# The other core's tiles turned by DMA transposes instead of TensorE transposes

## The chip, the cores and the metric

The kernel runs on the eight cores of one Trainium2 chip, one program with different inputs. The metric is the device time of the slowest core in microseconds (us). A verdict of faster or slower between two kernels is given from 2%.

## The reference, cut to what matters

One transformer layer in which attention and the feed-forward part both start from the same normalised input; batch 4, 2048 tokens, width 2048, 16 query heads of 128 that share one key head and one value head, hidden width 8192:

```python
xn = _layernorm(x, axis=-1)
q = (xn @ Wq).reshape(B, T, 16, 128); k = xn @ Wk; v = xn @ Wv
scores = einsum('bihd,bjd->bhij', q, k) / sqrt(128), causal
attn_out = softmax(scores) @ v, heads joined, @ Wo + bo
ffn_out = (silu(xn @ w_gate.T) * (xn @ w_up.T)) @ w_down.T
return x + attn_out + ffn_out
```

## The kernel before, in words

**Cut over cores.** Two cores share a batch element. Each owns every second token (8 tiles of 128, `x_own`) and computes their output rows. Keys and values are needed for all 2048 tokens, so each core also normalises the 8 tiles of the other core (`x_oth`, tiles t = 8 to 15) and computes keys and values from them; nothing passes between cores.

**Phases on TensorE.** The work is a list of phases. A slot is one group of 16 matmuls of 128x512 (L487) into one of four PSUM banks (`ring`): a quarter of 128 hidden units x 512 tokens of gate (g) or up (u), or one head's queries (q). Slots 0 to 15 make hidden block 0; then comes `back("down", 0)`, 128 matmuls (L538) whose 32 results VectorE adds into `y_sb` (L776). Slots 16 to 31 make hidden block 1, then down 1, then slots 32 to 39 the queries of heads 0 to 3; from slot 40 on, scores, softmax and the product with the values are laid between the slots. Other transfers: GpSimd loads weights (L351 gate, up and q; L359 down and Wo) in the order of a list of events, each released by `p_ring`, TensorE's count of finished groups. ScalarE makes the tanh of a gate (L620), VectorE the two products behind it (L723 for a gate, L727 for an up).

**The other core's tiles before.** For tile t = 8+i these things happen, written out by slot number:
- SyncE (SP) loads the tile into one half of `probsT` (`x_st`, L318); from tile 10 on it first waits until ScalarE has normalised tile t-2 (`a_xn`).
- At slot 14+2i (`NORM_IN`) VectorE makes the tile's statistics (`moments`, L698 to L703), GpSimd the power -0.5 (L364), VectorE the shift (L707); ScalarE writes the normalised tile in bf16, 128 tokens x 2048, to `xn_nat` (`normalise`, L589), one of two halves of `probs`.
- At the start of slot 16+2i (`OTH_AT`) TensorE transposes its 16 blocks of 128x128 (`transposes`, L417): 8 into PSUM tile `turn`, 8 into `avps`. VectorE copies `turn` (L711) and ScalarE `avps` (L594) into `xnT_oth`, one of two quarters of `qaT`.
- Behind the 16 matmuls of slot 16+2i TensorE runs `keys_values`: 16 matmuls of 128x128 for the keys (L435), 16 for the values (L439), into `score2`; ScalarE copies them out (L601, L603).

In slots 13 and 15 `own_keys_values` makes the keys and values of the core's own tiles (L448, L455). Own tiles are normalised and transposed by the same functions in slots 0 to 11. The engines run their lists in order: on ScalarE and VectorE slot j's part begins with the work behind the group of slot j-1 (`after_slot(j - 1)`), then the copies out of PSUM, then the normalisation. DMA transposes exist already, further on: after each softmax SP turns the probabilities (L326), at most 1024 columns each, from 287.5 us on. From there a sub-unit with tk of 0, 1, 2, 3 has 256, 512, 768, 1024 columns; from tk = 4 a unit has one of 1024 and one with the rest. The seventh issue (311.3 us) and the eighth (314.8) have 1024 columns, and so have the two at 400.8 and 403.0.

Of the kernel before, what the change touches and what calls it, by code (L numbers as in the profile page):

```python
# [18 lines left out]
NT = 8  # L19
# [17 lines left out]
OTH_AT = {16 + 2 * i: NT + i for i in range(NT)}  # L37
OWN_KV_AT = {13: 0, 15: 1}

NORM_IN = {14 + 2 * i: NT + i for i in range(NT)}  # L40


PAIR_QUARTER = [0, 1, 2, 3, 0, 2, 0, 2]
# [125 lines left out]
def build_nc():  # L169
    nc = bass.Bass("TRN2", target_bir_lowering=False)  # L170
    C = Counts()

    x_own_d = nc.dram_tensor("x_own", [TO, D], F32, kind="ExternalInput").ap()
    x_oth_d = nc.dram_tensor("x_oth", [TO, D], F32, kind="ExternalInput").ap()
# [11 lines left out]
    with contextlib.ExitStack() as ctx:  # L186
# [6 lines left out]
        def sem(name):  # L193
            return ctx.enter_context(nc.semaphore(name))
# [27 lines left out]
        xn_nat = [probs[:, i * 2048:(i + 1) * 2048] for i in range(2)]  # L222
# [40 lines left out]
        def x_tile(t):  # L263
            return y_sb[:, t * 2048:(t + 1) * 2048] if t < NT else x_st[t % 2]

        def xnT_tile(t):
            if t < NT:
                return xnT.rearrange("p (dc t) -> p dc t", dc=16)[:, :, t * 128:(t + 1) * 128]
            return xnT_oth[t % 2].rearrange("p (dc t) -> p dc t", dc=16)
# [12 lines left out]
        d_own = [sem(f"d_own{t}") for t in range(NT)]  # L282
        d_oth = [sem("d_oth0"), sem("d_oth1")]
        d_gu = [sem(f"d_gu{i}") for i in range(N_CHUNK)]
        d_wd, d_out = sem("d_wd"), sem("d_out")

        g_half, g_rstd, v_bo = sem("g_half"), sem("g_rstd"), sem("v_bo")
# [2 lines left out]
        p_k, p_v, a_k, a_v = sem("p_k"), sem("p_v"), sem("a_k"), sem("a_v")  # L290
# [9 lines left out]
        def turned(E, sub):  # L300
            E.wait_ge(d_pt[sub.n % N_PROB], 16 * (sub.n // N_PROB + 1))

        def x_landed(E, t):
            if t < NT:
                E.wait_ge(d_own[t], 16)
            else:
                E.wait_ge(d_oth[t % 2], 16 * ((t - NT) // 2 + 1))

        def sync_program(E):
            for t in range(NT):  # L310
                if t >= 4:
                    E.wait_ge(d_gu[3 + (t - 4) // 2 * 2], 16)
                E.dma_start(out=x_tile(t), in_=x_own_d[t * 128:(t + 1) * 128, :]).then_inc(d_own[t], 16)
            E.wait_ge(d_wkv, 16)
            for t in range(NT, 2 * NT):
                if t >= NT + 2:
                    E.wait_ge(a_xn, t - 1)
                E.dma_start(out=x_tile(t), in_=x_oth_d[(t - NT) * 128:(t - NT + 1) * 128, :]).then_inc(d_oth[t % 2], 16)  # L318
            for sub in C.subs:
                E.wait_ge(v_scale, sub.n + 1)  # L320

                if sub.pair >= PAIR_BACK[sub.tk]:
                    E.wait_ge(p_av, sub.pair - PAIR_BACK[sub.tk] + 1)
                n = sub.cols // 128
                j0 = sub.key0 // 128
                E.dma_start_transpose(out=pair_T(sub.pair)[:, j0:j0 + n, sub.hh, :],  # L326
                                      in_=prob(sub)).then_inc(d_pt[sub.n % N_PROB], 16)
            E.wait_ge(p_av, len(C.pair_of))
            E.dma_start(out=bo_sb, in_=bo_d).then_inc(d_bo, 16)
            y_cols = y_d.rearrange("(tt p) c -> p tt c", p=128)  # L330
            y_done = y_sb[:, :].rearrange("p (tt c) -> p tt c", tt=NT)
            for es in range(3):
                E.wait_ge(v_ring, C.freed[C.k_tile["down", 15, NT - 1, es]][1])
                E.dma_start(out=y_cols[:, :, es * 512:(es + 1) * 512],
                            in_=y_done[:, :, es * 512:(es + 1) * 512]).then_inc(d_out, 16)
            for tt in range(NT):
                E.wait_ge(v_ring, C.freed[C.k_tile["down", 15, tt, 3]][1])
                E.dma_start(out=y_cols[:, tt, 1536:2048], in_=y_done[:, tt, 1536:2048]).then_inc(d_out, 16)
            E.wait_ge(d_out, 16 * (NT + 3))
# [61 lines left out]
        def tensor_program(E):  # L401
# [6 lines left out]
            def transposes(t):  # L408
                E.wait_ge(a_xn, t + 1)
                if t == 0:  # L410
                    E.wait_ge(d_const, 32)
                for half in range(2):
                    if t:
                        E.wait_ge(a_xnt if half else v_xnt, t)
                    for q8 in range(8):
                        dc = half * 8 + q8
                        mm = E.transpose(turn2[half][:, q8 * 128:(q8 + 1) * 128],  # L417
                                         xn_nat[t % 2][:, dc * 128:(dc + 1) * 128], id_sb[:, :])
                    mm.then_inc(p_xnt, 1)
# [8 lines left out]
            def keys_values(j):  # L428
                kv_free(C.kv_n[j])
                t = OTH_AT[j]  # L430
                E.wait_ge(v_xnt, t + 1)
                E.wait_ge(a_xnt, t + 1)
                src = xnT_tile(t)
                for dc in range(DC):
                    mm = E.matmul(score2[:, 0:128], wkv_sb[:, dc * 128:(dc + 1) * 128], src[:, dc, :],  # L435
                                  start=(dc == 0), stop=(dc == DC - 1))
                mm.then_inc(p_k, 1)
                for dc in range(DC):
                    mm = E.matmul(score2[:, 512:640], src[:, dc, :],  # L439
                                  wkv_sb[:, 2048 + dc * 128: 2048 + (dc + 1) * 128],  # L440
                                  start=(dc == 0), stop=(dc == DC - 1))
                mm.then_inc(p_v, 1)
# [63 lines left out]
            def attend(pair):  # L506
                for sub in C.subs_of[pair]:
                    turned(E, sub)
                if pair:
                    E.wait_ge(a_av, pair)  # L510
                else:
                    E.wait_ge(a_xnt, 16)
                n = 2 * (C.pair_of[pair].tk + 1)
                for jt in range(n):
                    mm = E.matmul(avps[:, 0:256], v_sb[:, jt * 128:(jt + 1) * 128],  # L515
                                  pair_T(pair)[:, jt, :, :], start=(jt == 0), stop=(jt == n - 1))
                mm.then_inc(p_av, 1)
# [23 lines left out]

            def slot(j):
                burst(j)
                if j in OTH_AT:
                    transposes(OTH_AT[j])
                group(j)
                if j in OTH_AT:
                    keys_values(j)
                if j in OWN_KV_AT:
                    own_keys_values(j)  # L550
# [33 lines left out]
        def scalar_program(E):  # L584
            def normalise(t):
                E.wait_ge(v_nmr, t + 1)
                if t >= 2:
                    E.wait_ge(p_xnt, 2 * (t - 2) + 2)
                E.activation(xn_nat[t % 2], x_tile(t), AF.Identity,  # L589
                             bias=ln(t, 29), scale=ln(t, 28)).then_inc(a_xn, 1)  # L590

            def xnt_out(t):
                E.wait_ge(p_xnt, 2 * t + 2)
                E.copy(xnT_tile(t)[:, 8:16, :],  # L594
                       turn2[1].rearrange("p (dc t) -> p dc t", dc=8)).then_inc(a_xnt, 1)
# [83 lines left out]
            for n in [4] + [len(what) for kind, what in C.phases[2:] if kind == "slots"]:  # L679
                for i in range(n):  # L680
                    if i:
                        after_slot(j - 1)
                    if j in OTH_AT:
                        xnt_out(OTH_AT[j])
                    if j in NORM_IN:
                        normalise(NORM_IN[j])
                    if j in C.score_at:
                        exps(C.score_at[j])
                    if j in C.av_at:
                        av_out(C.av_at[j])  # L690
                    j += 1
                after_slot(j - 1)

        def vector_program(E):
# [14 lines left out]
            def xnt_out(t):  # L709
                E.wait_ge(p_xnt, 2 * t + 1)  # L710
                E.tensor_copy(xnT_tile(t)[:, 0:8, :],  # L711
                              turn2[0].rearrange("p (dc t) -> p dc t", dc=8)).then_inc(v_xnt, 1)
# [106 lines left out]
            for kind, what in [("slots", range(4))] + C.phases[1:]:  # L819
                if kind != "slots":  # L820
                    back(kind, what)
                    continue
                for i in range(len(what)):
                    if j in C.score_at:
                        row_max(C.score_at[j])
                    if i:
                        after_slot(j - 1)
                    if j in OTH_AT:
                        xnt_out(OTH_AT[j])
                    if j in NORM_IN:  # L830
                        moments(NORM_IN[j])
                        shift(NORM_IN[j])
                    j += 1
                after_slot(j - 1)
# [81 lines left out]
```

## Time and profile before

| | |
|---|---|
| runs of the kernel before | 1775.27, 1775.71, 2131.59 us; median 1775.71 |
| the profiled execution | 1775.88 us |
| its spans, eight cores | 1769.6 to 1774.3 us (core 4 the longest) |
| TensorE busy, of core 4's span | 1730.6 us |
| DMA queue of GpSimd (q0) | 118.50 MB, 41.5% of 16 engines' span |
| DMA queue of SP (q1) | 63.99 MB, 16.9% |

The span is from the first to the last instruction of a core; the execution's own time has a little around it. Times in the trace are counted from the start of core 4's span. PE is TensorE, PEld its weight loads, DVE VectorE, ACT ScalarE, POOL GpSimd, SP SyncE; a q behind a name is the engine's sequencer. L487 is line 487 of the kernel before. A landing is the time from issuing a DMA to its last completion count.

### The profile page before, as it was taken

The page shows a single profiled execution, that of the slowest core. Times are in us where ns is not written, and L with a number is a line of the kernel's source. Part 1 is how long each engine was busy: PE and PEld are TensorE (multiplying, and loading weights), DVE is VectorE, ACT ScalarE, POOL GpSimd, SP SyncE. Part 2 cuts the span into 40 slices and gives each one's busy share as a digit, 9 for nine tenths or more (in the row PEclk, how much of TensorE's full clock was granted, in tenths as well). Part 3 has the DMA queues.
Part 4 walks back from the last instruction along what each step waited for, and adds up shares of the span by engine and source line. Part 5 has one row for each costly group of instructions (what it writes and reads, how often), then busy time and mean ns, then how long its engine had stood idle before and what let it go on. Part 6 is the DMA issues. An engine that isn't in the chain of part 4 may idle for free.

```text
span 1774.3 us, 25888 instructions; the slowest of 8 cores (1769.6 to 1774.3 us)
## 1 busy us (share of the span) xinstructions
PE 1730.6 (98%) x8816; PEld 840.2 (47%) x8816; DVE 1027.4 (58%) x1864; ACT 370.2 (21%) x726; POOL 128.9 (7%) x246
## 2 busy tenths in 40 slices
PE   4899999999999999999999999999999999999998
PEld 3455644444444444444444444444444444444443
DVE  3436453666656677457667565577666735554725
ACT  3312302222142211331221314311213110000000
POOL 1101100000000000001000010000000000000100
PEclk9899999999999999999999999999999999999999
DMA  9377464656756566468357574676556655533605
GB/s 219 93 157 151 115 100 64 110 101 97 113 100 103 98 113 102 72 111 140 65 91 115 89 125 71 114 117 99 83 97 94 112 103 95 95 63 57 105 15 189
DMA packets 193134, 184.25 MB, mean 104 GB/s; under 512 B 157808, under 2 KB 157936, under 8 KB 190704
## 3 DMA queue, kind: packets, MB, share of 16 engines
q0 software_dynamic: 32400, 118.50, 41.5%
q1 hardware_dynamic: 160320, 63.99, 16.9%
q8 instruction: 76, 1.25, 0.3%
q14 instruction: 50, 0.41, 0.1%
q10 hardware_dynamic: 288, 0.10, 0.0%
HBM read 254.90 MB, written 8.39 MB: 148 GB/s over the span
## 4 chain that ended last, share of the span: by engine, by line
PE 96%; DVE 1%; ACT 1%; issue 1%; DMA 0%; POOL 0%; DVEq 0%; ACTq 0%; POOLq 0%
PE ring L487 54%; PE ring L538 31%; PE score L502 4%; PE avps L515 4%; PE ring L472 1%; ACT probs L589 1%; PE turn L417 1%; PE avps L417 0%; DVE ln_st L698 0%; PE score L439 0%; PE score L455 0%; PE score L435 0%; DMA y_sb<-x_own 0%; PE score L448 0%; DVE stats L742 0%
## 5 line engine op out<-in xcount | busy, mean ns | idle before, releaser
L487 PE MATMUL ring<-xnT,gu_ring 128*128 128x512 bf16 x4528 | 1013.4, 379 | 0.0
L487 PEld LDWEIGHTS ring<-xnT,gu_ring 128*128 128x128 bf16 x4528 | 442.0, 98 | 513.4 <-issue 1.4
L776 DVE TENSOR_TENSOR y_sb<-y_sb,ring 128x512 f32<-128x512 f32 x640 | 436.1, 687 | 107.6 <-PE ring L538 106.0
L538 PE MATMUL ring<-wd_sb,hact 128*128 128x512 bf16 x2048 | 444.8, 379 | 0.6 <-DVE y_sb L776 0.6
L538 PEld LDWEIGHTS ring<-wd_sb,hact 128*128 128x128 bf16 x2048 | 200.2, 98 | 242.5 <-issue 1.5
L639 ACT ACTIVATE probs<-score,stats 128x1024 bf16<-128x1024 f32 (+2 forms) x192 | 171.8, 895 | 589.9 <-DVE stats L739 589.9
L739 DVE TENSOR_REDUCE stats<-score 128x1 f32<-128x1024 f32 (+3 forms) x128 | 131.0, 1024 | 128.3 <-PE score L502 121.5
L736 DVE TENSOR_TENSOR score<-score,mask_sb 128x256 f32<-128x256 f32 x128 | 55.4, 433 | 197.7 <-PE score L502 197.7
L620 ACT ACTIVATE gated<-ring 128x512 f32<-128x512 f32 x128 | 76.3, 596 | 423.2 <-PE ring L487 411.5
L723 DVE SCALAR_TENSOR_TENSOR gated<-gated,ring 128x512 f32<-128x512 f32 x128 | 87.4, 683 | 130.1 <-ACT gated L620 130.1
L727 DVE SCALAR_TENSOR_TENSOR hact<-gated,ring 128x512 bf16<-128x512 f32 x128 | 87.6, 684 | 99.5 <-PE ring L487 97.1
L538 PE MATMUL ring<-wd_sb,qaT 128*128 128x512 bf16 x512 | 111.2, 379 | 0.0
L502 PE MATMUL score<-kT,qaT 128*128 128x512 bf16 (+1 forms) x320 | 93.5, 357 | 1.9 <-ACT probs L639 1.9
L351 POOL DMA_DIRECT2D gu_ring<-wg_l x64 | 34.2, 535 | 656.8 <-PE ring L487 583.9
L538 PEld LDWEIGHTS ring<-wd_sb,qaT 128*128 128x128 bf16 x512 | 50.0, 98 | 60.5
L515 PE MATMUL avps<-probsT,v_sb 128*128 128x256 bf16 x576 | 73.3, 272 | 0.1
L515 PEld LDWEIGHTS avps<-probsT,v_sb 128*128 128x128 bf16 x576 | 56.0, 98 | 16.8 <-issue 3.3
L742 DVE TENSOR_REDUCE stats<-score 128x1 f32<-128x256 f32 (+3 forms) x64 | 52.8, 825 | 6.6
L359 POOL DMA_DIRECT2D wd_sb<-wd_l x64 | 33.9, 531 | 292.9 <-PE ring L538 292.9
L502 PEld LDWEIGHTS score<-kT,qaT 128*128 128x128 bf16 x320 | 30.0, 98 | 43.6 <-issue 11.0
L351 POOL DMA_DIRECT2D gu_ring<-wu_l x64 | 34.0, 531 | 221.3 <-PE ring L487 177.4
L638 ACT ACTIVATE stats<-stats 128x1 f32<-128x1 f32 x64 | 18.9, 295 | 135.0 <-DVE stats L744 135.0
(52 smaller groups left out, 521.1 us busy)
## 6 DMA issues: line engine op xcount, KB each, us to landing
gu_ring<-wg_l POOLq DMA_DIRECT2D x64, 512.0 KB, 7.6
gu_ring<-wu_l POOLq DMA_DIRECT2D x64, 512.0 KB, 7.3
wd_sb<-wd_l POOLq DMA_DIRECT2D x64, 512.0 KB, 7.5
y_sb<-x_own SPq DMA_DIRECT2D x8, 1024.0 KB, 13.6
probsT<-x_oth SPq DMA_DIRECT2D x8, 1024.0 KB, 6.6
gu_ring<-wq_l POOLq DMA_DIRECT2D x16, 512.0 KB, 6.9
wd_sb<-wo_l POOLq DMA_DIRECT2D x16, 512.0 KB, 7.5
y<-y_sb SPq DMA_DIRECT2D x3, 2048.0 KB, 6.9
```

Of the source, the lines that this page charges most:

```text
L351: E.dma_start(out=gu_ring[:, n % N_CHUNK * 2048:(n % N_CHUNK + 1) * 2048], in_=chunk_src[n]).then_inc(d_gu[n % N_CHUNK], 16)
L487: mm = E.matmul(out, w[:, dc * 128:(dc + 1) * 128], xnT[:, dc * 1024 + th * 512: dc * 1024 + (th + 1) * 512], start=(dc == 0), stop=(dc == ...
L502: mm = E.matmul(score2[:, lo:hi], qa(sub.head, sub.tk), kT[:, sub.key0 + lo: sub.key0 + hi], start=True, stop=True)
L515: mm = E.matmul(avps[:, 0:256], v_sb[:, jt * 128:(jt + 1) * 128], pair_T(pair)[:, jt, :, :], start=(jt == 0), stop=(jt == n - 1))
L538: mm = E.matmul(out, lhs, wd_sb[:, es * 2048 + i * 512: es * 2048 + (i + 1) * 512], start=(i == 0), stop=(i == 3))
L620: E.activation(gated[:, (n - 1) % 2 * 512:((n - 1) % 2 + 1) * 512], ring[k % N_RING], AF.Tanh, scale=0.5).then_inc(a_tanh, 1)
L639: E.activation(prob(sub), score2[:, 0:sub.cols], AF.Exp, bias=negm(sub), accum_out=zsum(sub)).then_inc(a_exp, 1)
L723: E.scalar_tensor_tensor(buf, buf, 1.0, ring[k % N_RING], ALU.add, ALU.mult).then_inc(v_ring, 1)
L727: E.scalar_tensor_tensor(hact[:, hq * 1024 + th * 512: hq * 1024 + (th + 1) * 512], buf, 0.5, ring[k % N_RING], ALU.mult, ALU.mult).then_i ...
L736: E.tensor_add(diagonal, diagonal, mask_sb[:, :]).then_inc(v_mask, 1)
L739: E.reduce_max(negm(sub), score2[:, 0:sub.cols], axis=AX.X, negate=True).then_inc(v_max, 1)
L776: E.tensor_add(ysl, ysl, ring[k % N_RING]).then_inc(v_ring, 1)
```

## The change

For tiles 8 to 15 the transposes on TensorE, and the copies out of PSUM on VectorE and ScalarE, are taken out. In their place SP issues one DMA transpose per tile, `xn_nat` (128 x 2048) to `xnT_oth`, with two new semaphores `d_xt`. SP's loop now goes by tile t: wait until t is normalised, load tile t+2 (tiles 8 and 9 are loaded ahead of the loop), from tile 10 on wait for the values of tile t-2 (`p_v`, since their source is overwritten), transpose t. `keys_values` waits for the transpose of its tile, and `normalise` from tile 10 on for that of tile t-2. The normalisation moves one slot ahead, from 14+2i to 13+2i, on VectorE, GpSimd and ScalarE. `attend` waits for 8 copies into xnT rather than 16.

```diff
-NORM_IN = {14 + 2 * i: NT + i for i in range(NT)}
+NORM_IN = {13 + 2 * i: NT + i for i in range(NT)}
...
+        def oth_turned(E, t):
+            E.wait_ge(d_xt[t % 2], 16 * ((t - NT) // 2 + 1))
...
             E.wait_ge(d_wkv, 16)
-            for t in range(NT, 2 * NT):
+            def load_oth(t):
+                E.dma_start(out=x_tile(t), in_=x_oth_d[(t - NT) * 128:(t - NT + 1) * 128, :]).then_inc(d_oth[t % 2], 16)
+
+            load_oth(NT)
+            load_oth(NT + 1)
+            for j, t in OTH_AT.items():
+                E.wait_ge(a_xn, t + 1)
+                if t + 2 < 2 * NT:
+                    load_oth(t + 2)
                 if t >= NT + 2:
-                    E.wait_ge(a_xn, t - 1)
-                E.dma_start(out=x_tile(t), in_=x_oth_d[(t - NT) * 128:(t - NT + 1) * 128, :]).then_inc(d_oth[t % 2], 16)
+                    E.wait_ge(p_v, C.kv_n[j - 4])
+                E.dma_start_transpose(out=xnT_tile(t), in_=xn_nat[t % 2]).then_inc(d_xt[t % 2], 16)
...
                 t = OTH_AT[j]
-                E.wait_ge(v_xnt, t + 1)
-                E.wait_ge(a_xnt, t + 1)
+                oth_turned(E, t)
...
                 else:
-                    E.wait_ge(a_xnt, 16)
+                    E.wait_ge(a_xnt, NT)
...
                 burst(j)
-                if j in OTH_AT:
-                    transposes(OTH_AT[j])
                 group(j)
...
                 E.wait_ge(v_nmr, t + 1)
-                if t >= 2:
+                if t >= NT + 2:
+                    oth_turned(E, t - 2)
+                elif t >= 2:
                     E.wait_ge(p_xnt, 2 * (t - 2) + 2)
...
-                    if j in OTH_AT:
-                        xnt_out(OTH_AT[j])
                     if j in NORM_IN:
                         normalise(NORM_IN[j])
...
-                    if j in OTH_AT:
-                        xnt_out(OTH_AT[j])
                     if j in NORM_IN:
                         moments(NORM_IN[j])
```

## Rows read from the trace of the kernel before

**Rows 1.** The page: head, and busy time (share of the span) by engine

```profile
span 1774.3 us, 25888 instructions; the slowest of 8 cores (1769.6 to 1774.3 us)
...
PE 1730.6 (98%) x8816; PEld 840.2 (47%) x8816; DVE 1027.4 (58%) x1864; ACT 370.2 (21%) x726; POOL 128.9 (7%) x246
```

**Rows 2.** The page, part 4: shares of the chain that ended last, by line

```profile
PE ring L487 54%; PE ring L538 31%; PE score L502 4%; PE avps L515 4%; PE ring L472 1%; ACT probs L589 1%; PE turn L417 1%; PE avps L417 0%; DVE ln_st L698 0%; PE score L439 0%; PE score L455 0%; PE score L435 0%; DMA y_sb<-x_own 0%; PE score L448 0%; DVE stats L742 0%
```

**Rows 3.** Spans and mean granted TensorE clock of two cores

```profile
core 4: 1774.3 us, clock 0.994
core 5: 1773.3 us, clock 0.994
```

**Rows 4.** Chain in order of time, 149 to 160 us: start us, us, what

```profile
149.72 0.45 PE turn L417 x8
150.17 0.45 PE avps L417 x8
150.62 3.45 PE ring L487 x16
154.07 0.89 PE score L435 x16
...
159.31 0.45 PE turn L417 x8
```

**Rows 5.** Windows, 149.56 to 226.25: length; PE, PEld, DVE, ACT, POOL busy; clock; DMA share, GB/s

```profile
149.56:226.25 76.69, 76.69 (x641) 46.49 (x640) 36.85 (x74) 29.85 (x39) 6.72 (x12) 1.00 0.53 124
```

**Rows 6.** Groups of instructions, 149.5 to 226.3 us: busy us, mean ns | idle

```profile
L723 DVE SCALAR_TENSOR_TENSOR gated<-gated,ring 128x512 f32<-128x512 f32 x8 | 5.5, 688 | 17.1 <-ACT gated L620 17.1
...
L417 PE MATMUL turn<-id_sb,probs 128*128 128x128 bf16 x64 | 4.9, 219 | 0.0
...
L620 ACT ACTIVATE gated<-ring 128x512 f32<-128x512 f32 x8 | 4.7, 586 | 4.8 <-PE ring L487 4.8
```

**Rows 7.** Timeline of VectorE, then ScalarE, 150 to 158 us: start, us, instruction

```profile
151.04 2.46 DVE L698 BATCH_NORM_STATS2 ln_st<-probsT 128x6 f32<-128x512 f32 x4
...
154.95 0.21 DVE L707 TENSOR_SCALAR ln_st<-ln_st 128x1 f32<-128x1 f32 x1 [0.82 <-POOL ln_st L364]
...
155.31 2.09 ACT L589 ACTIVATE probs<-probsT,ln_st 128x2048 bf16<-128x2048 f32 x1 [3.59 <-DVE ln_st L707]
```

**Rows 8.** Line L318, loads issued at 89.6 and 89.9, at 157.5, at 167.8 us

```profile
DMA to landing us min/median/max: 12.5/15.2/18.0
...
DMA to landing us min/median/max: 8.1/8.1/8.1
...
DMA to landing us min/median/max: 6.2/6.2/6.2
```

**Rows 9.** Line L326: all issues; then the one at 287.5, 311.3, 314.8 us

```profile
L326 SPq DMA_TRANSPOSE probsT<-probs x192: 1167/1232/3697, 287.5 to 1434.3; - x192
...
DMA to landing us min/median/max: 2.3/3.5/9.4
...
DMA to landing us min/median/max: 2.4/2.4/2.4
...
DMA to landing us min/median/max: 3.2/3.2/3.2
...
DMA to landing us min/median/max: 6.1/6.1/6.1
```

**Rows 10.** Windows: two transposes of 1024 columns; one x_oth load; one weight load

```profile
400.80:406.20 5.40, 4.93 (x23) 2.08 (x22) 3.09 (x6) 1.39 (x3) 0.53 (x1) 1.00 0.63 100
165.00:175.00 10.00, 10.00 (x89) 6.18 (x87) 5.16 (x11) 3.89 (x5) 0.70 (x2) 1.00 0.31 107
207.00:217.00 10.00, 10.00 (x88) 6.15 (x86) 4.98 (x10) 3.93 (x6) 1.13 (x2) 1.00 0.32 54
```

**Rows 11.** Landings: wq load issued at 188.6 us (L351), wd load at 150.3 (L359)

```profile
DMA to landing us min/median/max: 8.0/8.0/8.0
...
DMA to landing us min/median/max: 13.5/13.5/13.5
```

More of the change, by code:

```diff
@@ L284, in build_nc @@
         d_gu = [sem(f"d_gu{i}") for i in range(N_CHUNK)]
+        d_xt = [sem("d_xt0"), sem("d_xt1")]
         d_wd, d_out = sem("d_wd"), sem("d_out")
```

## The prediction, made before the kernel was run

> **What bounds the kernel now.** I read the page's head first: TensorE is busy for 1730.6 of 1774.3 us, and no other engine is over 58% [rows 1]. The chain of waits says the same: 54% of it is the matmuls of L487 and 31% those of L538, all TensorE's; the TensorE transposes (turn, avps, L417) are 1% and less [rows 2]. Core 4 sets the time with a span of 1774.3 us at a clock of 0.994; the execution took 1775.88 us, 1.6 more than that span, and stands 0.2 over the median of 1775.71. Core 5 is 1.0 us shorter at the same clock [rows 3]. Next I read the stretch that the change touches, slots 16 to 31, 149.56 to 226.25 us. TensorE is busy there for 76.69 of 76.69 us at full clock, VectorE for half, ScalarE for 40%, the DMA engines for 0.53 [rows 5]. So whatever TensorE no longer does there comes off the end one for one, if nothing makes it wait; and a wait counts in full.
>
> **What is removed.** In the chain each even slot begins with two pieces of eight transposes, 0.45 us each, and the next such piece starts 9.59 us later (149.72 to 159.31) [rows 4]. The group lines have 64 transposes into turn in the stretch, 219 ns each with overlap; the same number goes into avps [rows 6]. Eight tiles x 0.90 = 7.2 us go. The 16 copies out of PSUM (VectorE L711, ScalarE L594) go too, worth nothing on the path: both engines have idle time there [rows 5], and the one who waited for the copies was keys_values, a whole group (3.45 us) later. Without the transposes two slots take 2 x 3.45 + 2 x 0.89 = 8.7 us.
>
> **What is added: a chain that must be done in time.** For tile t, keys_values at slot 16+2i (i = t-8) now waits for a DMA. What stands ahead of it: slot 13+2i's statistics on VectorE, the power on GpSimd and L707, 155.16 - 151.04 = 4.1 us; 0.15 to the start of L589 and 2.1 us in it [rows 7]; then SP wakes, issues the load of x_oth tile t+2 (0.33 us) and only behind it the transpose. The wait for p_v in front of the transpose is for a keys_values that ended before slot 13+2i began, so it is free.
>
> The load: 6.2 us to landing undisturbed (issued 167.8), 8.1 while down 0's weights still stream (issued 157.5) [rows 8]; a wd load issued at 150.3 took 13.5, to 163.8 [rows 11].
>
> The transpose of 2048 columns isn't in the trace. 256 columns land in 2.4 us, 1024 in 3.2 alone and in 6.1 with a weight load in flight; issuing takes 1.2 us whatever the size [rows 9]. Two of 1024 columns are 2048: 0.63 x 5.4 = 3.4 us of all 16 DMA engines. A load of x_oth is 0.31 x 10 = 3.1, a weight load 0.32 x 10 = 3.2 [rows 10]. Does it run beside the load ahead of it in SP's queue, or behind? The nearest row is the first pair of x_oth loads, issued 0.4 us apart: they land after 12.5 and 18.0 us [rows 8], one behind the other. So I take load + 3.4. Bounds: 0 beyond the load if it slips in beside it (4.9 alone, less than the load's 6.2); above, 12.2, twice the 1024 columns that met a weight load.
>
> The Trainium skill, "DMA: Bandwidth & Descriptors", section "Queues, rings and completion order", says that each DMA engine takes a queue's descriptors in ring order and goes round between queues by packet; by that rule, the 12.5 and 18.0 agree, and a transpose waits for the load of its own queue and shares with GpSimd's. Its section "Latency and other measured facts" has 261 GB/s for a DMA transpose with a strided middle dimension. By an estimate from that page 512 KB would take 2.0 us, and the sum would be that of the first rival below; the windows say 3.4 us here, and the measurement decides.
>
> **Walk through the slots (core 4).** Slot 16 starts at 149.7, 17 at 154.9, 19 at 163.6, 20 at 167.1. VectorE starts the statistics once slot j-1's gate is out (tanh 0.6 on ScalarE, 0.7 on VectorE [rows 6]).
> - Tile 8 (slot 13) and 9 (slot 15) are turned before or during down 0, more than 20 us early. VectorE's 4.1 us in slot 15 come before the last hact (L727); down 0 wants that only after 4 tiles of its output, at 125.5, and it comes near 118. Cost 0.
> - Tile 10: statistics from 154.5, normalised at 160.9, load issued at 161.0, lands 167.2, plus 0.5 for the rest of down 0's weights, transpose +3.4 = 171.1. Due 170.5. Late 0.6.
> - Tile 11: statistics 163.0 (the gate of slot 17 waits on ScalarE for L589), normalised 169.4, load 175.7, turned 179.1. Due 171.1 + 1.8 + 2 x 3.45 = 179.8. In time by 0.7: a stall at one tile gives its length to the next.
> - Tile 12: 171.8, 178.1, 184.4, 187.8; due 179.8 + 8.7 = 188.5. In time by 0.7.
> - Tile 13: 180.6, normalised 186.9. GpSimd issued the first wq load at slot 24's start, 185.0. Weight load, load and transpose are 3.2 + 3.1 + 3.4 = 9.7 us of the DMA engines, from about 188: 198. Before, such a meeting let the wq load land after 8.0 us [rows 11]. Due 197.2. Late about 1.2 with a little lost in mixing.
> - Tiles 14 and 15 have no load ahead; with a wq load beside them they land some 8 us after L589, against the 9.5 or more that are left. Cost 0.
>
> Behind TensorE's wait the next group is queued, and behind that the slots of all engines; nothing later catches up. In the other direction ScalarE's L589 waits for the transpose two tiles back, which has landed 5 us or more before. SP has nothing else to do before its softmax transposes at 287.5. All loads of GpSimd are released by TensorE's own count, so they move with it.
>
> **Sum.** -7.2 + 0.6 + 1.2 = -5.4: 1775.9 - 5.4 = 1770.5 us.
>
> **Rivals.**
> 1. All hidden: the transpose overlaps the load or streams faster, nothing is late: 1775.9 - 7.2 = 1768.7. For it: I am only 0.6 late at tile 10, and core 5's span shows that not every core is as slow. Against: core 4 sets the time, and four tiles are within about 1 us of their due time.
> 2. Slower than before: the transpose becomes the pace. Tile t's slot 13+2i starts when tile t-2's keys_values ends; from there 6.1 us to the end of L589, 6.2 for the load and x for the transpose, then 1.8 for keys_values: two tiles take 14.1 + x, against 19.2 before. It decides from x = 5.1. With x = 7.5 (transpose packets shared with other traffic at half speed) tiles 10 to 13 cost 2 x 2.4 = 4.8, the first two and the last two still give 1.8 each, the wq meeting costs 1.2: +2.4, 1778.3. At the upper bound of 12.2 it is 2 x 7.1 + 0.9 - 1.8 = +13.3, 1789.2. For it: 1024 columns took 6.1 beside a weight load. Against: 3.2 alone, and weights come only once in 8.7 us from slot 24 on.
> 3. In between, x from 4 to 5: tiles 10 to 13 keep almost nothing of their gain, about 1774.
> 4. Blocks one after another. If each 128-column block cost what an issue costs, 16 x 1.23 = 19.7 us, two tiles with a load take 33.8 and two without 27.6: 2 x 14.6 + 8.4 - 1.8 = +35.8, 1811.7 us, 2.0% slower. Against: 1024 columns, 8 blocks, land 0.8 us after 256 columns would [rows 9]. The Trainium skill, "VectorE: DVE Perf Modes", section "The three transpose paths", gives a DMA transpose of one 128x128 block 1309 ns against TensorE's 390, and its rules prefer TensorE where PSUM will do. By that figure the estimate for 16 blocks is 20.9 us.
>
> The change not doing what it says could only be that TensorE still waits for the removed copies; the counts of a_xnt drop from 16 to 8 where attend waits, so no.
>
> **How the numbers follow.** Forecast 1770.5 (1769.4 to 1772.5) 45%; rival 1 27%; rival 3 15%; rival 2 11%; rival 4 2%. The range takes in rival 1 with 0.7 below it, rival 3, and rival 2 up to x = 7.5: 1768 to 1778. No case that I hold likely moves more than 2% (35.5 us), which is about what a measurement of this kernel can tell from no change; what could be gained is at most 0.4%. Faster 1%, within 2% 97%, slower 2%.
>
> **What would show it.** Right: 64 instructions fewer in each of turn and avps, no transposes after tile 7; two slots every 8.7 us; short waits of TensorE in keys_values (L435's matmuls, or their weight loads) for a DMA at tile 10 and 13, about 2 us together; DMA_TRANSPOSE issued right behind each L318 load, landing 3 to 4 us after it. Wrong: a wait at every second tile (rival 2), none (rival 1), transposes landing over 5 us after the load. The time itself would be wrong outside 1768 to 1778.

## The result and the profile after

The changed kernel took 1788.43 us, median of 6 runs (1784.69 to 2087.64), against 1776.67 us for the kernel before beside it: a ratio of 1.0068 with an interval of 1.0057 to 1.0080. The forecast was 1770.5 with a range up to 1778.0: outside, and on the wrong side. The difference is clear of its interval but below the 2% from which this document calls a kernel slower. (The 2087.64 is an execution with a lower clock on one die; the ratios, and the medians and ranges of the experiments, leave such executions out.) The profiled execution took 1784.69 us.

The page of the kernel after, head, engines and queues:

```profile
span 1783.1 us, 25584 instructions; the slowest of 8 cores (1770.4 to 1783.1 us)
...
PE 1724.1 (97%) x8688; PEld 833.9 (47%) x8688; DVE 1022.4 (57%) x1856; ACT 362.6 (20%) x718; POOL 128.3 (7%) x246
...
q0 software_dynamic: 32400, 118.50, 39.6%
q1 hardware_dynamic: 176960, 68.18, 19.8%
```

Against [rows 1] there are 128 matmuls fewer, as many as were to go, and TensorE is busy for 6.5 us less, though the span grew by 8.8. So time is lost in waiting. SP's queue carries 4.19 MB and 16,640 packets more (160,320 before): eight transposes of 512 KB, some 2080 packets each. Next the cores, in the view of spans and clocks:

```profile
core 0: 1773.8 us, clock 0.992
core 1: 1779.9 us, clock 0.990
core 2: 1772.9 us, clock 0.992
core 3: 1783.1 us, clock 0.991
core 4: 1783.1 us, clock 0.990
core 5: 1771.0 us, clock 0.993
core 6: 1770.4 us, clock 0.993
```

Before, the spans lay within 1769.6 to 1774.3; now cores 1, 3 and 4 stand apart and have the lowest clocks. TensorE's waits, 150 to 240 us, of cores 3, 0 and 6 in turn (in all, times, longest):

```profile
PE score L446 <- DMA qaT<-probs: 14.4, 1, 14.4
...
PE score L446 <- DMA qaT<-probs: 6.4, 1, 6.4
...
PE score L446 <- DMA qaT<-probs: 4.0, 1, 4.0
```

L446 is the first matmul of `keys_values`, and each core waits there for a transpose. These are two different events. The first comes early in the stretch: core 3 waits at tile 10, and cores 1, 4 and 5 already at tile 9, for 14.9, 12.1 and 5.6 us. The second is at tile 13, where cores 0, 2, 6 and 7 wait 6.4, 6.0, 4.0 and 3.9 us, and cores 4 and 5 wait 4.6 and 1.9 more. The chain in time of core 3:

```profile
159.64 2.10 ACT probs L600
...
161.81 0.33 SPq L320
...
162.23 23.38 DMA qaT<-probs
185.61 0.14 issue
185.74 1.86 PE score L446 x16
187.61 1.71 PE score L450 x16
189.31 7.14 PE ring L498 x32
196.46 0.89 PE score L446 x16
```

Tile 10 is normalised by 161.74, and its load (L320) and transpose are issued at once, as forecast. But the transpose lands after 23.38 us where the forecast had load + 3.4 = 9.6. And the wait costs more than its length: the 16 matmuls of L446 take 1.86 us where a tile later they take 0.89. The windows of core 3 show why (TensorE's granted clock is the third figure from the end; the last two are DMA share and GB/s):

```profile
132.00:140.00 8.00, 8.00 (x39) 3.63 (x38) 6.42 (x10) 0.00 (x0) 1.58 (x3) 1.00 1.34 49
176.00:185.70 9.70, 0.00 (x0) 0.00 (x0) 1.81 (x5) 0.00 (x0) 0.55 (x1) 0.50 1.26 142
185.75:189.65 3.90, 3.90 (x34) 3.62 (x35) 0.00 (x0) 0.51 (x3) 0.00 (x0) 0.50 1.01 305
```

TensorE had nothing to do from 171.3 us on. At 176.0, inside the wait, the granted clock falls to 0.50 of full speed, the 1.2 GHz level, and stays there for 13.7 us: 9.7 of them are still wait, and in the last 3.9 TensorE works at half speed. The first window is the other find: the DMA engines have a share of 1.34 (the times of packets are added up, also where they overlap) and move only 49 GB/s. Core 0 in the same window, then core 3 of the kernel before:

```profile
132.00:140.00 8.00, 7.95 (x38) 3.64 (x38) 6.42 (x10) 0.00 (x0) 1.59 (x3) 1.00 1.02 184
```

```profile
132.00:140.00 8.00, 8.00 (x39) 3.64 (x38) 6.41 (x10) 0.00 (x0) 1.85 (x4) 1.00 1.02 161
```

What is in flight there is tile 9's transpose. Line L330 (the transposes): tile 9's, issued at 120.6 us on core 3 and at 120.0 on core 1, where TensorE's wait is for this very transpose; then core 0's of tile 9 at 119.3 and of tile 13 at 186.6:

```profile
L330 SPq DMA_TRANSPOSE qaT<-probs x1: 12197/12197/12197, 120.6 to 120.6; - x1
...
DMA to landing us min/median/max: 36.8/36.8/36.8
...
L330 SPq DMA_TRANSPOSE qaT<-probs x1: 40297/40297/40297, 120.0 to 120.0; - x1
...
  PE score L446: 14.9, 1
...
DMA to landing us min/median/max: 53.3/53.3/53.3
```

```profile
L330 SPq DMA_TRANSPOSE qaT<-probs x1: 6712/6712/6712, 119.3 to 119.3; - x1
...
DMA to landing us min/median/max: 10.5/10.5/10.5
...
L330 SPq DMA_TRANSPOSE qaT<-probs x1: 7682/7682/7682, 186.6 to 186.6; - x1
...
  PE score L446: 6.4, 1
...
DMA to landing us min/median/max: 15.7/15.7/15.7
```

Tile 9's took 36.8 us on core 3, 53.3, 51.0 and 47.4 on cores 1, 4 and 5, 19.8 on core 7, and 8.6 to 12.8 on cores 0, 2 and 6. On core 1 it landed at 173.3 us, and TensorE wanted it at 158.5. The weights that are loaded during down 0 suffer with it. Line L363 (gate and up weights), 110 to 152 us: core 3, core 0, and core 3 of the kernel before (its L351):

```profile
DMA to landing us min/median/max: 13.1/31.2/34.4
...
DMA to landing us min/median/max: 5.8/8.1/10.9
```

```profile
DMA to landing us min/median/max: 6.1/10.2/13.7
```

**Where the time of core 3 went** (1771.1 before, 1783.1 after). From the start of slot 16 to the start of down 1 every core took 76.69 us before; core 3 now takes 86.02: -7.14 for TensorE's transposes, +14.4 the wait, +2.07 the low clock (1.86 + 1.71 + 7.14 in place of 2 x 0.89 + 6.90 is 2.03 of it). That is +9.33. What follows is 1.63 shorter, and slot 16 begins 4.35 later, which moves by 4 to 5 us from core to core without the change too (145.0 to 149.6 before). +9.33 - 1.63 + 4.35 = +12.05.

### The profile page after: what moved, and what is told of

It reads as the page before. It is cut to its first block, busy times and chain, and to the rows that moved or that the text cites. A ratio compares the mean times of both kernels' runs of the same rounds, so it can differ in the third digit from the quotient of the medians.

```text
span 1783.1 us, 25584 instructions; the slowest of 8 cores (1770.4 to 1783.1 us)
## 1 busy us (share of the span) xinstructions
PE 1724.1 (97%) x8688; PEld 833.9 (47%) x8688; DVE 1022.4 (57%) x1856; ACT 362.6 (20%) x718; POOL 128.3 (7%) x246
## 3 DMA queue, kind: packets, MB, share of 16 engines
q1 hardware_dynamic: 176960, 68.18, 19.8%
## 4 chain that ended last, share of the span: by engine, by line
PE 94%; DVE 2%; ACT 1%; DMA 1%; issue 1%; another core or an unknown queue 1%; POOL 0%; DVEq 0%; ACTq 0%; SPq 0%; POOLq 0%
PE ring L498 53%; PE ring L549 31%; PE score L513 4%; PE avps L526 4%; PE ring L483 1%; DMA qaT<-probs 1%; ACT probs L600 1%; DVE ln_st L707 1%; DMA y_sb<-x_own 0%; PE score L466 0%; PE score L459 0%; PE score L446 0%; PE score L450 0%; PE turn L429 0%
## 5 line engine op out<-in xcount | busy, mean ns | idle before, releaser
L748 DVE TENSOR_REDUCE stats<-score 128x1 f32<-128x1024 f32 (+3 forms) x128 | 131.1, 1024 | 128.3 <-PE score L513 121.6
L363 POOL DMA_DIRECT2D gu_ring<-wg_l x64 | 34.1, 533 | 650.7 <-PE ring L498 580.2
L513 PEld LDWEIGHTS score<-kT,qaT 128*128 128x128 bf16 x320 | 30.0, 97 | 43.2 <-issue 10.6
L363 POOL DMA_DIRECT2D gu_ring<-wu_l x64 | 33.9, 530 | 218.0 <-PE ring L498 174.0
## 6 DMA issues: line engine op xcount, KB each, us to landing
y_sb<-x_own SPq DMA_DIRECT2D x8, 1024.0 KB, 14.4
```

The source lines that it names most:

```text
L363: E.dma_start(out=gu_ring[:, n % N_CHUNK * 2048:(n % N_CHUNK + 1) * 2048], in_=chunk_src[n]).then_inc(d_gu[n % N_CHUNK], 16)
L513: mm = E.matmul(score2[:, lo:hi], qa(sub.head, sub.tk), kT[:, sub.key0 + lo: sub.key0 + hi], start=True, stop=True)
L748: E.reduce_max(negm(sub), score2[:, 0:sub.cols], axis=AX.X, negate=True).then_inc(v_max, 1)
```

## The experiments

Each is the changed kernel, or turn_first (experiment 2) where it says so, with the edit shown; `...` marks what is left out, such as counts of semaphores that follow from the edit. Ratios are to the kernel before on the same chip.

**1. te_two: tiles 8 and 9 back on TensorE, with their copies; 10 to 15 by DMA.** BY_DMA is NT + 2, tile 10.

```diff
...
                     load_oth(t + 2)
-                if t >= NT + 2:
+                if t >= BY_DMA:
                     E.wait_ge(p_v, C.kv_n[j - 4])
-                E.dma_start_transpose(...)
+                    E.dma_start_transpose(...)
...
```

> Tiles 8 and 9 go back to TensorE's transposes; 10 to 15 stay with the DMA, in the change's order. Mixing theory (a 2048-column transpose that meets GpSimd's dense weight stream of down 0 crawls together with it, 36.8 us for tile 9 on core 3, and the backlog makes tile 10 late): no wait over 2 us at tile 10 on any core, a wait of 2 to 6 us at tile 13 stays (wq load), 1771 to 1776 us. Order theory (the load of tile t+2 ahead of the transpose in SP's queue is the cost): tile 10 still waits 6 us or more on several cores, 1782 us or more.

1776.22 us, 1.0021 [0.9993, 1.0049]. No core waits for a transpose at tile 10 or 11 (two cores wait 0.9 and 1.1 us at tile 12), and no weight load takes over 13.7 us. At tile 13 every core waits 1.3 to 4.0 us. Core 5's waits, 150 to 225 us:

```profile
PE score L451 <- DMA qaT<-probs: 4.9, 2, 3.8
```

So the large loss begins with tiles 8 and 9, and the wait at tile 13 is a loss of its own: behind its own queue's load, with a wq load beside them, the transpose lands 10.6 to 14.4 us after its issue, where the forecast's walk had 9.8 to spend (187.4 to 197.2).

**2. turn_first: the transpose of tile t ahead of the load of tile t+2.**

```diff
-                if t + 2 < 2 * NT:
-                    load_oth(t + 2)
                 if t >= NT + 2:
                     E.wait_ge(p_v, C.kv_n[j - 4])
                 E.dma_start_transpose(...)
+                if t + 2 < 2 * NT:
+                    load_oth(t + 2)
```

> All eight tiles by DMA; SP issues the transpose of tile t ahead of the load of tile t+2. Order theory: no wait over 1 us in keys_values, 1769 to 1771 us. Mixing theory: tile 9 still meets down 0's weights, on some core it takes over 25 us and tile 10 waits over 8 us; 1780 to 1790 us; only the wait at tile 13 shrinks.

1769.46 us, 0.9958 [0.9928, 0.9988]: 0.4% shorter than before, below the 2% of a verdict, but clear of 1. Slot 16 to down 1 takes 69.55 us on all cores (69.66 on core 0), 7.14 less than before. Core 4, L328 (its transposes of tiles 9 to 15), then the window over that stretch:

```profile
L328 SPq DMA_TRANSPOSE qaT<-probs x7: 1325/3322/6142, 118.0 to 204.7; - x7
...
DMA to landing us min/median/max: 4.3/5.8/8.7
```

```profile
148.06:217.60 69.54, 69.12 (x505) 39.32 (x512) 29.23 (x59) 21.03 (x30) 6.05 (x11) 1.00 0.86 167
```

The whole gain that was forecast for TensorE is there once nobody waits. Tile 9 lands after 6.0 to 13.5 us on every core. Experiment 1 spoke for the mixing theory, this one for the order theory; experiments 4 and 6 ask how the two go together. The same kernel a second time (**turn_first_again**):

> The kernel of turn_first once more, on the same chip as te_two_tf, to settle a difference below 1%: 1768 to 1772 us, ratio to the kernel before 0.994 to 0.998.

1771.78 us, 0.9985 [0.9970, 1.0000]; ten runs of 1769.63 to 1775.89 and one of 1782.94. In its profile tile 9 took 16.1 us on core 5, and core 6 waited 3.1 us at tile 15. So waits are rare with this order, not impossible; what made the run of 1782.94 long no profile shows.

**3. halves: every transpose as two of 1024 columns, in the change's order.** Was it the size of one issue?

```diff
-                E.dma_start_transpose(out=xnT_tile(t), in_=xn_nat[t % 2])...
+                for h in range(2):
+                    E.dma_start_transpose(out=xnT_tile(t)[:, 8 * h:8 * h + 8, :],
+                                          in_=xn_nat[t % 2][:, h * 1024:(h + 1) * 1024])...
...
```

> Each transpose is issued as two of 1024 columns, all else as in the change. Size theory (one issue of 2048 columns is too long for the queue: issues take 5.1 us at least, where 1024 columns took 1.2): issues of 1.2 to 3 us, tile 9 lands in under 15 us, 1769 to 1774 us. Mixing and order theories: tile 9 over 25 us on some core, as in the change, 1782 to 1790 us.

1786.15 and 1787.55 us, 1.0066 [1.0045, 1.0088], as the change. Core 4, its first four half transposes (L331):

```profile
L331 SPq DMA_TRANSPOSE qaT<-probs x4: 1331/3904/28848, 105.8 to 118.5; - x4
...
DMA to landing us min/median/max: 13.7/27.3/52.5
```

The size of an issue is not the cause.

**4. lf89: turn_first, with the load ahead only for tiles 8 and 9.** Which of the two orders matters?

```diff
-                if t + 2 < 2 * NT:
+                if t < NT + 2:
                     load_oth(t + 2)
...
+                if NT + 2 <= t < 2 * NT - 2:
+                    load_oth(t + 2)
```

> As turn_first for tiles 10 to 15, but the loads of tiles 10 and 11 go ahead of the transposes of tiles 8 and 9, as in the change. If the loss at tile 10 comes from these two pairs alone: tile 9 over 25 us on several cores, tile 10 waits 4 to 15 us on some, none at tile 13, 1776 to 1785 us. If the order at tile 10 itself is what costs: no wait over 2 us, 1769 to 1772 us.

1784.59 us (1780.45 to 1791.43), 1.0057 [1.0032, 1.0082]. Cores 1, 2 and 3 have tile 9 land after 55.9, 53.6 and 55.5 us; the other five, at 8.6 to 16.3 us, don't wait and have spans of 1764.4 to 1766.5. Cores 1 and 2 wait 14.1 and 11.9 us at tile 9, and nobody waits at tile 13. Core 3's waits:

```profile
PE ring L500 <- issue: 15.8, 1, 15.8
PE score L448 <- DMA qaT<-probs: 7.1, 1, 7.1
```

"ring <- issue" stands at the start of a group, where TensorE waits for its weights: the crawl reached them too (loads of up to 45.5 us on core 3). turn_first differs from this kernel in the order at tiles 8 and 9 alone, so that order makes the large loss.

**5. no_kv_wait: `keys_values` multiplies the own tile t-8, which is long there, and waits for nothing** (the other core's keys and values are left out). At slot 32 ScalarE waits for the last two transposes.

```diff
-                oth_turned(E, t)
-                src = xnT_tile(t)
+                src = xnT_tile(t - NT)
...
```

> The DMA transposes are all made, but keys_values multiplies the core's own tile t-8 instead and waits for none of them (the other core's keys and values are left out). If the whole loss is TensorE's wait for the transposes and the clock behind it: 1768 to 1770 us, no wait over 1 us from slot 16 on. If the slowed weight loads or the late normalisation also hold TensorE: 1773 us or more, with waits for weights (ring) in slots 16 to 31.

1776.26 us (1768.96 to 1795.04), 1.0014 [0.9978, 1.0050]. In the profiled execution six cores end at 1761.8 to 1767.4, but core 1, whose tile 9 took 51.9 us, at 1778.2 and core 7 (55.0) at 1775.7. Core 1 waited in `keys_values`, at tile 12, for another reason. TensorE's wait, then ScalarE's for tile 10's transpose:

```profile
PE score L445 <- ACT v_sb L613: 9.3, 1, 9.3
...
  ACT probs L599: 19.3, 1
```

ScalarE stood in `normalise` of tile 12, which may not overwrite tile 10's source before that is turned (it landed 32.6 us after its issue, at 193.9), and what TensorE needed from ScalarE was queued behind. Two waits guard the same late transpose; taking away one can hand the loss to the other. Not always: on core 0 tile 9 took 51.6 us, and its span is 1761.8.

**6. tf_hold9: turn_first, with tile 9's transpose held until down 0's second tile of output.** Two theories for the long landing: it is caught behind the load in its own queue, or its packets mix badly with GpSimd's weight stream. Here no load is in its queue and the stream is dense.

```diff
+                if t == NT + 1:
+                    E.wait_ge(p_ring, C.k_tile["down", 0, 0, 1] + 1)
...
```

> As turn_first, but SP holds the transpose of tile 9 until TensorE has finished the ninth of down 0's 32 results (about 130 us), when GpSimd's weight loads follow each other every 2 to 4 us. Mixing theory (a transpose that meets the dense weight stream crawls, whatever its place in SP's queue): tile 9 takes over 25 us on several cores, weight loads over 20 us, tile 10 waits over 5 us on some core, 1775 us or more. Queue theory (it crawls only behind a load of SP's own): tile 9 under 15 us on every core, 1769 to 1772 us.

1774.99 us, 1.0009 [0.9964, 1.0053]. On all eight cores the transpose lands after 33.2 to 39.7 us, and TensorE waits for it at tile 9, 1.4 to 7.9 us. Core 3:

```profile
L330 SPq DMA_TRANSPOSE qaT<-probs x1: 20907/20907/20907, 128.5 to 128.5; - x1
...
  PE score L448: 2.6, 1
...
DMA to landing us min/median/max: 34.3/34.3/34.3
```

The queue theory falls. The trace's packets, counted by queue in stretches of 4 us on core 3 (each count takes in up to some 30 packets of 4 bytes; the load of x in SP's queue is left out):

```
from us   weights (q0)         transpose (q1)
140       202 packets, 709 KB  202 packets,  52 KB
144       209          786     209           54
148       223          787     223           57
152       194          725     195           50
160        28           57     667          163
164         0            0    2096          524   (the next tile's)
```

One for one: for each packet of weights, nearly all of 4 KB, one 256-byte packet of the transpose. With no weights beside them 2096 such packets pass within one such stretch, at 18 ns each; in the stream they need some 30 us. The change's own traces show the same for tile 9. Core 4, packets of the transpose and of the weights:

```
from us   136  140  144  148  152  156
transpose 180  194  167  177  172  190
weights   180  197  167  177  171  190
```

Cores 1 and 5 show it too (core 1: 199 and 202, 169 and 169, 203 and 202 from 148, 152 and 156 us). That is the mechanism of the long landing. It is not all of the loss: the weights hardly suffer here (10 to 16 us for those issued from 130 us on; 22 to 28 on core 2), where the mixing theory had loads of over 20 us on several cores.

**7. hold_half9 and hold9_half_packets: less of the transpose in the stream; more packets in the stream.** Both are tf_hold9 otherwise. The first holds only the second half of tile 9 (1024 columns); the second holds the whole, and cuts each weight load in two of 1024 columns, packets of 2 KB.

```diff
 hold_half9:
+                for h in range(2):
+                    if h and t == NT + 1:
+                        E.wait_ge(p_ring, C.k_tile["down", 0, 0, 1] + 1)
 hold9_half_packets:
-                E.dma_start(out=gu_ring[:, ...2048 columns], in_=chunk_src[n])...
+                for h in range(2):
+                    E.dma_start(out=gu_ring[:, at:at + 1024],
+                                in_=chunk_src[n][:, h * 1024:(h + 1) * 1024])...
```

> As tf_hold9, but every transpose is two of 1024 columns, and of tile 9 only the second is held until about 130 us; the first goes at once. In tf_hold9 the packets of the held transpose and of the weight loads came one for one (209 and 209 in 4 us on core 3), so its 2080 packets took 28 us. One-for-one theory: 1040 packets at some 50 a us are about 18 to 21 us, landing 16 to 22 us after issue, and tile 10 does not wait over 1 us. If meeting the stream costs a fixed stall instead: 30 us or more, as before.

> As tf_hold9, but GpSimd issues each weight load as two of 1024 columns, so that a packet carries half the bytes and twice as many weight packets pass in the same time. One-for-one theory: the held transpose of tile 9 gets twice the turns and lands in 16 to 24 us instead of 33 to 40. If it shares by bytes or by time: 33 us or more again. GpSimd's issues double to 1.1 us per load; total time is not the question, 1770 to 1785 us.

hold_half9: 1777.35 us (1768.68 to 1780.20), 1.0009 [0.9998, 1.0021]. The half landed after 24.7 to 30.4 us, above what was expected; the first of its packets passed 4 to 6 us after the issue, and from there to the landing its 1024 packets took 19.5 to 25.4 us, one for one (core 1: 188/186, 211/211, 173/176 in 4 us). hold9_half_packets: 1777.86 us, 1.0010 [0.9999, 1.0022], landings 30.1 to 33.7 us, not the expected 16 to 24. The counts say what was overlooked:

```
from us   weights (q0)         transpose (q1)
144       334 packets, 592 KB  334 packets,  86 KB
148       364          674     360           92
152       270          488     272           70
156       314          578     312           80
```

Still one for one, now at up to 360 in 4 us in place of some 205: the rate of the transpose does follow the number of weight packets. But with smaller packets the weight stream lasts longer, and in tf_hold9 the stream ended while some 700 packets were still left on seven of the cores, which then passed at once. The time expected was wrong; the one for one rule held in both.

**8. extra_down1: turn_first, with two more transposes of 2048 columns issued into down 1, where SP's queue has no load at all.**

```diff
...
+            E.wait_ge(p_ring, C.k_tile["down", 1, 0, 1] + 1)
+            for i in range(2):
+                E.dma_start_transpose(out=probsT[:, i * 2048:(i + 1) * 2048]..., in_=xn_nat[i])...
...
```

> As turn_first, plus two transposes of 2048 columns that nobody but the first exponentials waits for, issued about 8 us into down 1, when no load of x is left and GpSimd's weight loads come every 3 to 7 us. Mixing theory: one of them lands after over 20 us and weight loads go from 7 to 9 us up to over 15 on some core. Queue theory: both land within 15 us, weight loads stay under 13 us. Time 1768 to 1773 us in either case.

1799.95 us, 1.0140 [1.0118, 1.0162]. Cores 4 and 5 were the longest, and had a granted clock of 0.8 (mean) from 43 to 204 us, ahead of the extra transposes; the other six end at 1765.0 to 1771.5 in the profile, so the time decides nothing. The landings do: 10.0 to 37.8 us for the first, 28.4 to 55.8 for the second, and weight loads of up to 46 us. Core 6, the extra transposes, then the weight loads of gate, up and q from 205 to 262 us, then TensorE's wait for the first exponentials:

```profile
L337 SPq DMA_TRANSPOSE probsT<-probs x2: 1317/17456/33594, 222.4 to 223.8; - x2
...
DMA to landing us min/median/max: 23.8/39.8/55.8
...
DMA to landing us min/median/max: 4.9/9.9/44.6
```

```profile
PE score L521 <- ACT probs L661: 6.8, 1, 6.8
```

The crawl needs no load of SP's own queue and isn't bound to down 0: a dense weight stream is enough.

**9. tf_norm14: turn_first, with the normalisation back at 14+2i.** Was the earlier slot needed?

```diff
-NORM_IN = {13 + 2 * i: NT + i for i in range(NT)}
+NORM_IN = {14 + 2 * i: NT + i for i in range(NT)}
```

> As turn_first, with the normalisation back at slots 14+2i. From a slot's start to the end of L600 it is 6.1 us, to which 4.3 to 5 us of transpose come, against 12.1 us until keys_values: in time by about 1 us where no weight load is met, late by 1 to 3 us at tiles 12 and 13 where one is. Waits of 0 to 4 us in all, 1769 to 1774 us. If the move by one slot is needed throughout: waits at most tiles, 1776 us or more.

1781.15 us, 1.0022 [0.9982, 1.0062]. Three waits of 1.8 to 4.0 us on every core, at tiles 9, 12 and 14 (core 0: 8.9 us in all). It was.

**10. te_two_tf: experiments 1 and 2 together.**

> Tiles 8 and 9 by TensorE, tiles 10 to 15 by DMA with the transpose ahead of the load: no transpose near the dense stream at all. Saves 6 x 0.9 = 5.4 us of TensorE. If turn_first still loses something now and then to tile 9 meeting weight loads, this one is as fast or faster, with a smaller spread; if not, it is 1.8 us slower than turn_first: 1770 to 1772 us against 1769 to 1771.

1770.61 us, 0.9971 [0.9960, 0.9983]. Core 4's waits, 149 to 222 us:

```profile
PE score L451 <- DMA qaT<-probs: 0.7, 1, 0.7
PE score L451 <- DVE qaT L729: 0.4, 1, 0.4
```

The stretch takes 71.85 us (72.8 on two cores): two tiles' transposes, 1.8, and a wait are given back against 69.55. But its six runs lie within 1769.93 to 1771.95, where turn_first's two series together, 19 runs with a median of 1771.12, go from 1768.03 to 1782.94. Both come out 0.15 to 0.4% below the kernel before, less than a verdict asks for, and in turn_first's second series the interval reaches 1. te_two_tf is the steadier.

## Why the prediction was wrong, step by step

- **What is removed: right.** 7.2 us were counted; the stretch of turn_first is 7.14 shorter.
- **"Tile 8 (slot 13) and 9 (slot 15) are turned before or during down 0, more than 20 us early", at a cost of 0: the step that failed.** I asked when they were due, not what their transposes would meet. Tile 9's is issued at about 120 us behind a load, just before the weight loads of down 0's time become dense, and where it isn't through by then its small packets pass one for one with the weights' large ones (experiment 6). On cores 1, 4 and 5 it landed 53.3, 51.0 and 47.4 us after its issue, and tile 9 itself was late by 14.9, 12.1 and 5.6 us. The bound above, twice a row of 1024 columns = 12.2 us, came from a place where one weight load was in flight; in a stream of them a landing is 33 to 56 us.
- **Tile 10, "plus 0.5 for the rest of down 0's weights": fell with it,** on core 3, where tile 9 (36.8 us) was still in time. The backlog is what tile 10 met: the load ahead of it took 12.8 us, its transpose 23.4 (late 14.4, not 0.6). On core 0, without the backlog, it landed 7.1 us after its issue, in time: less than load + 3.4.
- **Tile 13, "late about 1.2": the right mechanism, mis-sized.** A transpose behind its own queue's load with a wq load beside them is late by 3.9 to 6.4 us on cores 0, 2, 6 and 7, and by 1.3 to 4.0 in te_two. Turning the order round removes it.
- **"issuing takes 1.2 us whatever the size": a median taken for the whole,** as the issues of [rows 9] reach 3.7 us. In the change an issue took 1.8 to 40.3 us. It is not where the sum failed.
- **A wait counts in full, and more:** I had no term for the clock. The granted clock was low for 13.7 to 17.1 us on cores 1, 3 and 4, mostly inside the wait; on core 3 it cost 2.07 us behind it.
- **Rivals.** Rival 2 had the right side by another way: no pace of one wait at every second tile, but one event. In that sense the loss wasn't among my cases, and that rival 2 at its upper bound comes to 1789.2, next to the measured 1788.43, is luck. The Trainium skill's rule, "DMA: Bandwidth & Descriptors", section "Queues, rings and completion order", that a DMA engine goes round between queues by packet, stood in the prediction. The packet counts here, 202 to 202, agree with it, if what the trace counts as a packet is what that section calls one, which no run here shows. I used it for "shares with GpSimd's" and not for what it does to a transfer whose packets are a sixteenth of its neighbour's in size.

**Shown and not shown.** Shown: the one for one passing, and that the order at tiles 8 and 9 sets off the large loss (experiments 1, 2, 4). Argued only: that the order matters because the load ahead delays the transpose into the dense stream. It fits that tile 9 is through after at most 13.5 us in turn_first, and that held until about 128 us it meets the stream on all eight cores. Open: on cores 1, 3 and 4 the weights crawl as well (most loads 20 to 34 us). From 136 to 140 us core 3's trace has 19 weight packets and 116 of the transpose, at a mean of 414 ns each, 100 KB in all, where one for one passing would leave the weights near full rate. Weight loads of over 20 us came with the load ahead of tile 9's transpose on 3 or 4 cores of each profile, with none on one core of tf_hold9 and on six of extra_down1; why it begins on one core and not on its neighbour no run settles, and no run that would take it apart was made.

## What to carry to other kernels

Ask of a moved transfer not only when it is due but what it flows beside: a DMA transpose of 2048 columns is 2080 packets of 256 bytes, and next to a weight stream that is never empty it got one packet in turn, whatever its bytes. Issue it ahead of the loads that nobody needs soon, keep it out of dense streams, and leave on TensorE the tiles that would fall into one. Look at every core, and at which tile each one waits: only three of the eight waited over 12 us, not all at the same tile, and other cores are the longest in other executions.

## What the runs showed of the hardware

- A 512 KB transpose alone lands in 4.3 to 4.5 us (te_two_tf), its packets passing within one 4 us stretch; in a dense weight stream 33 to 56 us.
- Issuing one of 2048 columns takes SP 1.3 to 2.2 us when its queue is empty, 5.1 or more behind a load (6,712 ns above), and up to 40.3 in the crawl (40,297 ns above); one of 1024 columns alone 1.2 to 1.4.
- With a wait of 14.4 us the granted clock was at the 1.2 GHz level for 13.7 us, the last 3.9 of them behind the wait. In te_two waits of 3.3 to 4.0 us came with 3.4 to 6.8 us of it on six cores, those of 1.3 and 2.5 us with none.
